# A graph convolution kernel: layer 1's dense matrices of 128 nodes by half of the sources, in 39, 16 and 12 groups

### What is the reference?

```python
def _gcn_conv(x, src, dst, ew, W, b, n_nodes):
    xW = x @ W
    deg = segment_sum(ew, dst) + 1.0
    dinv = where(deg > 0, rsqrt(deg), 0.0)
    norm = dinv[src] * ew * dinv[dst]
    agg = segment_sum(norm[:, None] * xW[src], dst)
    agg = agg + (dinv * dinv)[:, None] * xW
    return agg + b
h1 = relu(_gcn_conv(layernorm(x), src, dst, ew, W1, b1, n))
h2 = relu(_gcn_conv(h1, src, dst, ew, W2, b2, n))
x = x + h2
x = x + moe(layernorm(x))       # 8 experts, top 2, gelu
```

### What does the change do?

Each matrix now has 128 nodes by half of the sources (49 blocks), so that every part is built and multiplied in two pieces, one after the other. The three parts hold 39, 16 and 12 groups, 67 in place of 46, which leaves 325 gathered groups in layer 1 in place of 346. Every tile is built twice, once for each piece, with a key of 196 columns in place of 392: a source of the other half gets a key that no column has. Three tiles go to a round and four blocks, `to_matrix` follows in the round of its `outer`, the one-hot factors have four buffers in place of two, and the row buffers are four in place of six. Layer 1 has 100 slots in place of 99. The test of whether the tiles fit their matrices is worked out in another way, earlier.

```diff
-DENSE = (27,11,8)
+DENSE = (39,16,12)
-DW = 65
-KW = WT * NB
-TB = 6
+DW = 128
+PIECES = 2
+HB = NB // PIECES
+KW = WT * HB
+HOT = 4
+TB = 4
-NS1 = 99
+NS1 = 100
-RATE = 3
+TILES = 3
+BLOCKS = 4
...
-    for groups in DENSE:
-        tile_at += range(n, n + groups * GT)
-        n += groups * GT + 1
-        block_at += [n + b // RATE for b in range(NB)]
-        n = block_at[-1] + 1
-        sum_at.append(n)
-        n += 3
+    for p, groups in enumerate(DENSE):
+        for c in range(PIECES):
+            tiles += [(p, c, t) for t in range(FIRST[p] * GT, FIRST[p + 1] * GT)]
+            tile_at += [n + t // TILES for t in range(groups * GT)]
+            n = tile_at[-1] + 1
+            block_at += [n + b // BLOCKS for b in range(HB)]
+            n = block_at[-1] + 1
+            sum_at.append(n)
+            n += 1
...
-    rows_in = [front[0], front[1], hS2[:, 0:D], hS2[:, D:2 * D], x2, work[:, 5 * D:6 * D]]
+    rows_in = [x2, free, hS2[:, 0:D], hS2[:, D:2 * D]]
...
-            pe.matmul(psY[b % 2][:, 0:KW], low_s[b % 2], key_s[b % 2], start=True, stop=True).then_inc(s_outer, 1)
+            pe.matmul(psY[b % 2][:, 0:KW], low_s[b % HOT], key_s[b % HOT], start=True, stop=True).then_inc(s_outer, 1)
...
-                m = pe.matmul(psY[k][:, 0:DW], rows_in[j % TB][:, k * P:(k + 1) * P], mat[:, b:b + (DW - 1) * NB + 1:NB],
-                              start=b == 0, stop=b == NB - 1)
+                m = pe.matmul(psY[k][:, 0:DW], rows_in[j % TB][:, k * P:(k + 1) * P], mat[:, b:b + (DW - 1) * HB + 1:HB],
+                              start=b == 0, stop=b == HB - 1)
...
         def hot(b):
-            wait(v, s_outer, b - 1)
-            v.tensor_scalar(low_s[b % 2], iota[:, :], low_t[:, b:b + 1], None, ALU.is_equal)
-            v.tensor_scalar(key_s[b % 2], iota_k, key_t[:, b:b + 1], ewT[:, b:b + 1], ALU.is_equal, ALU.mult).then_inc(s_hot, 1)
+            _, c, t = TILE[b]
+            wait(v, s_outer, b - HOT + 1)
+            v.tensor_scalar(low_s[b % HOT], iota[:, :], low_t[:, t:t + 1], None, ALU.is_equal)
+            v.tensor_scalar(key_s[b % HOT], iota_k, key_t[c][:, t:t + 1], ewT[:, t:t + 1], ALU.is_equal, ALU.mult).then_inc(s_hot, 1)
...
                 add(q, bases[PER[i] - 1 - r])
+                for b in built:
+                    to_matrix(b, places[b - built[0]])
                 if q + R < NG1:
                     selection(q + R)
                 if s and r == 1:
                     linear(0, s)
                     hidden1(s)
-                for b, n in enumerate(TILE_AT):
-                    if n + 1 == q:
-                        to_matrix(b, places[b - built[0]])
```

More of the change, by code:

```diff
@@ L64 @@
 NG1 = CUM[NI]
-NS1 = 99
+NS1 = 100
 NSL = max(NS1, NI)
-RATE = 3
-assert NG1 == NG - GD and GD < NI and ND <= D and KW <= 512 and NS1 >= NI and GD <= GQ
+TILES = 3
+BLOCKS = 4
+assert NG1 == NG - GD and GD < NI and KW <= 512 and NS1 >= NI and GD <= GQ and PIECES * HB == NB and TILES <= HOT
 assert NB % 2 == 0 and NG * GE >= NEDGE and FULLC == GC - 1 and R * GT == 16 and NI == NB == YS * (NI // YS) == 2 * NS and NG == NS * SG == GQ * QG and QG == GC
 def dense_places():
-    tile_at, block_at, sum_at, n = [], [], [], R
-    for groups in DENSE:
-        tile_at += range(n, n + groups * GT)
-        n += groups * GT + 1
-        block_at += [n + b // RATE for b in range(NB)]
-        n = block_at[-1] + 1
-        sum_at.append(n)
-        n += 3
-    return tile_at, block_at, sum_at
-TILE_AT, BLOCK_AT, SUM_AT = dense_places()
+    tiles, tile_at, block_at, sum_at, n = [], [], [], [], R
+    for p, groups in enumerate(DENSE):
[7 more added lines that the diff above has]
+            n += 1
+    return tiles, tile_at, block_at, sum_at
+TILE, TILE_AT, BLOCK_AT, SUM_AT = dense_places()
 assert SUM_AT[-1] < NG1 - R
@@ L110, in build @@
     accT = accbuf[:, :].rearrange("p (k n) -> p k n", k=KD)
-    first_edge, final_edge = accT[:, 0, 0:PAD], accT[:, 1, 0:PAD]
+    first_edge = accT[:, 0, 0:PAD]
     valid = accbuf[0:1, PAD + NP:PAD + NP + 2 * P][:, 0:2 * NSL].rearrange("o (l s) -> o l s", l=2)
     small = accbuf[0:1, KD * ACCW - P:KD * ACCW]
+    resb = sb("resb", [P, 2 * D])
+    past = resb[:, 0:ND]
+    out_of = sb("out_of", [P, 2])
     wbuf = sb("wbuf", [P, 2 * NEXP * KD * D])
@@ L146, in build @@
     assert at[0] <= 4 * GW and GC * OC <= GC * 2 * OH
[L147 to L150, removed]
+    mat = wbuf[:, 0:DW * HB]
+    at[0] = DW * HB
+    key_s = [behind(KW) for u in range(HOT)]
+    low_s = [behind(P) for u in range(HOT)]
     iota_k = behind(KW)
@@ L171, in build @@
     hS2 = work[:, 8 * D:10 * D]
-    rows_in = [front[0], front[1], hS2[:, 0:D], hS2[:, D:2 * D], x2, work[:, 5 * D:6 * D]]
+    rows_in = [x2, free, hS2[:, 0:D], hS2[:, D:2 * D]]
+    low_t, key_t = work[:, 5 * D:5 * D + ND], [work[:, 8 * D - ND:8 * D], past]
+    assert 2 * ND <= 3 * D
     assert len(rows_in) == TB
@@ L233, in build @@
     yS = xS
-    past = xS[0][:, 0:ND]
     unread = [t.rearrange("p (k n) -> p k n", k=KD) for t in (xS[1][:, :], b2_s[-1][:, :])]
     h1, h1T = tok, tokS[0]
-    res = [sb(f"res{u}", [P, D]) for u in range(2)]
+    res = [resb[:, u * D:(u + 1) * D] for u in range(2)]
     rw_s, b1_r = res[0][0:NEXP, :], res[1][0:NEXP * KD, 0:P]
-    low_t, key_t = res[0][:, 0:ND], res[1][:, 0:ND]
     st1 = sb("st1", [P, 6])
@@ L266, in build @@
     wide = [*part, *psH]
-    ps_first, ps_final = psT[:, 64:64 + ND], psT[:, D:D + ND]
+    ps_first, ps_out = psT[:, 64:64 + ND], psT[0:1, 64 + ND:64 + ND + P]
     def sums_of(l, n):
@@ L539, in _ @@
         pool.tensor_copy(first_edge, ident[:, 0:1].broadcast_to([P, P])).then_inc(s_edges, 1)
-        pool.tensor_copy(final_edge, ident[:, P - 1:P].broadcast_to([P, P])).then_inc(s_edges, 1)
         for t in range(NS):
@@ L736, in _ @@
             if k == NI:
-                act.wait_ge(s_dense, PH)
+                act.wait_ge(s_dense, PH * PIECES)
                 act.dma_start(w1_s, ew1.rearrange("e (k p) n -> p e k n", p=P)).then_inc(s_experts, 16)
@@ L827, in _ @@
             if t == SB:
-                pe.wait_ge(s_edges, 2)
+                pe.wait_ge(s_edges, 1)
                 pe.wait_ge(s_edgeC, 1)
-                pe.matmul(ps_first, first_edge, relT[:, 0:ND], start=True, stop=True)
-                pe.matmul(ps_final, final_edge, relT[:, 0:ND], start=True, stop=True).then_inc(s_ends, 1)
+                pe.matmul(ps_first, first_edge, relT[:, 0:ND], start=True, stop=True).then_inc(s_ends, 1)
+            if t == NS - 2:
+                pe.wait_ge(s_past, 1)
+                pe.transpose(ps_out, out_of[:, 0:1], ident[:, :]).then_inc(s_past, 1)
             if t + 2 < NTR:
@@ L1022, in outer @@
             wait(pe, s_mat, b - 1)
-            pe.matmul(psY[b % 2][:, 0:KW], low_s[b % 2], key_s[b % 2], start=True, stop=True).then_inc(s_outer, 1)
+            pe.matmul(psY[b % 2][:, 0:KW], low_s[b % HOT], key_s[b % HOT], start=True, stop=True).then_inc(s_outer, 1)
         def dense(j):
-            p, b = divmod(j, NB)
+            b = j % HB
             if b == 0:
-                pe.wait_ge(s_mat, FIRST[p + 1] * GT)
+                pe.wait_ge(s_mat, sum(place <= BLOCK_AT[j] for place in TILE_AT))
             pe.wait_ge(s_rowsin[j % TB], (j // TB + 1) * 16)
             for k in range(KD):
-                m = pe.matmul(psY[k][:, 0:DW], rows_in[j % TB][:, k * P:(k + 1) * P], mat[:, b:b + (DW - 1) * NB + 1:NB],
-                              start=b == 0, stop=b == NB - 1)
+                m = pe.matmul(psY[k][:, 0:DW], rows_in[j % TB][:, k * P:(k + 1) * P], mat[:, b:b + (DW - 1) * HB + 1:HB],
+                              start=b == 0, stop=b == HB - 1)
             m.then_inc(s_block, 1)
@@ L1185, in tables @@
             link(v.tensor_scalar(tbase[:, :], rows[0:1, 1, :], float(PAD), None, ALU.add))
[L1186 to L1189, removed]
             d0 = rows[0:1, 2, 0:ND]
@@ L1192, in tables @@
                                  rows[0:1, 1, 0:GD].unsqueeze(2).broadcast_to([1, GD, GT]), ALU.add))
-            begins, fits = small[:, 0:PH], small[:, PH:2 * PH + 1]
+            begins, fits, low = small[:, 0:PH], small[:, PH:2 * PH + 1], small[:, 2 * PH + 1:3 * PH + 1]
             for p in range(PH):
                 v.tensor_copy(begins[:, p:p + 1], d0[:, FIRST[p] * GT:FIRST[p] * GT + 1])
-            link(v.tensor_tensor(rows[0:1, 1, 0:ND], ps_final[0:1, :], relT[0:1, 0:ND], ALU.subtract))
-            link(v.tensor_reduce(fits[:, PH:PH + 1], rows[0:1, 1, 0:ND], axis=AX.X, op=ALU.max))
-            link(v.tensor_scalar(fits[:, PH:PH + 1], fits[:, PH:PH + 1], float(WT - 1), None, ALU.is_le))
+            v.wait_ge(s_past, 2)
+            link(v.tensor_reduce(fits[:, PH:PH + 1], ps_out, axis=AX.X, op=ALU.max))
             for p in range(PH):
                 tiles = slice(FIRST[p] * GT, FIRST[p + 1] * GT)
[L1201 to L1204, removed]
+                link(v.tensor_scalar(d0[:, tiles], d0[:, tiles], begins[:, p:p + 1], None, ALU.subtract))
```

(51 more changed lines are left out.)

### Where does the old version spend its time?

The page is one execution under the profiler, slowest core; times in us unless marked ns, Lnnn a source line. Parts: engine busy times, 40 slices in busy tenths (PEclk is TensorE's granted clock), DMA queues, the critical chain, the costliest instruction groups (busy, mean ns, idle before and its releaser), DMA issues.

```text
span 4267.8 us, 77490 instructions
## 1 busy us (share of the span) xinstructions
PE 3800.7 (89%) x25852; PEld 3503.5 (82%) x25853; DVE 2705.3 (63%) x9240; ACT 817.6 (19%) x2536; POOL 2867.4 (67%) x3015
## 2 busy tenths in 40 slices
PE   7768777888778878876699999999999999999999
PEld 7456666777667767866699999999999999999999
DVE  7745555324542452232388888888888888888887
ACT  4400000000000000000122222222222222222222
POOL 3077777756776676677577666666766666766663
PEclk9978989878888887788799999999999999999999
DMA  6443333444345435533433333333333333333332
GB/s 153 121 110 114 113 114 113 149 143 127 111 141 165 128 111 162 153 112 112 135 115 116 110 107 108 109 109 110 109 107 108 109 108 110 109 107 107 108 109 59
DMA packets 277054, 503.64 MB, mean 118 GB/s; under 512 B 62040, under 2 KB 181019, under 8 KB 276654
## 3 DMA queue, kind: packets, MB, share of 16 engines
q0 software_dynamic: 141696, 387.11, 31.7%
q1 hardware_dynamic: 127050, 105.43, 7.9%
q10 hardware_dynamic: 7908, 6.06, 0.6%
HBM read 459.56 MB, written 38.80 MB: 117 GB/s over the span
## 4 chain that ended last, share of the span: by engine, by line
PE 65%; POOL 20%; issue 8%; DMA 5%; DVE 1%; ACT 1%; SPq 1%; ACTq 0%; DVEq 0%; POOLq 0%
PE part L962 19%; POOL msg L575 19%; PE psH L947 16%; PE psY L956 16%; PE psY L1031 4%; PE psH L962 3%; DMA work<-ytab 2%; PE psG L893 1%; DMA msg<-ytab,srcT 1%; PE psG L912 1%; DMA ytab<-msg 1%; PE psT L937 1%; POOL sel L546 1%; PE psY L823 1%; PE psT L929 1%
## 5 line engine op out<-in xcount | busy, mean ns | idle before, releaser
L575 POOL DMA_INDIRECT msg<-ytab,srcT x2952 | 2817.6, 954 | 1270.8 <-issue 806.3
L962 PE MATMUL part<-sel,msg 128*128 128x96 f32 x9056 | 1161.4, 285 | 148.3 <-DMA msg<-ytab,srcT 148.3
L962 PEld LDWEIGHTS part<-sel,msg 128*128 128x128 f32 x9056 | 1137.2, 203 | 182.5 <-DMA msg<-ytab,srcT 125.7
L947 PEld LDWEIGHTS psH<-work,wbuf 128*128 128x128 f32 x6272 | 808.4, 192 | 35.4
L956 PE MATMUL psY<-wbuf,work 128*128 128x256 f32 x3136 | 822.2, 385 | 0.0
L947 PE MATMUL psH<-work,wbuf 128*128 128x128 f32 x6272 | 811.1, 275 | 0.0
L1345 DVE TENSOR_SCALAR sel<-iota,relT,ewT 128x96 f32<-128x96 f32 x2952 | 778.9, 342 | 2.1 <-ACT accbuf L657 1.2
L712 ACT ACTIVATE work<-psH,b_s 128x128 f32<-128x128 f32 x1568 | 491.0, 364 | 1407.7 <-PE psH L947 1407.7
L962 PEld LDWEIGHTS psH<-sel,msg 128*128 128x128 f32 x2752 | 438.4, 248 | 165.2 <-DMA msg<-ytab,srcT 150.7
L956 PEld LDWEIGHTS psY<-wbuf,work 128*128 128x128 f32 x3136 | 535.7, 191 | 40.6 <-ACT work L712 0.3
L962 PE MATMUL psH<-sel,msg 128*128 128x96 f32 x2752 | 448.8, 334 | 128.1 <-DMA msg<-ytab,srcT 128.1
(11 more groups left out here) (231 smaller groups left out, 2685.9 us busy)
## 6 DMA issues: line engine op xcount, KB each, us to landing
msg<-ytab,srcT POOLq DMA_INDIRECT x2952
work<-ytab SPq DMA_DIRECT2D x294, 128.0 KB, 3.4
ytab<-xS SPq DMA_DIRECT2D x100, 128.0 KB, 3.0
ytab<-msg SPq DMA_DIRECT2D x98, 128.0 KB, 1.8
xS<-in_x SPq DMA_DIRECT2D x98, 128.0 KB
out<-res SPq DMA_DIRECT2D x98, 128.0 KB
accbuf<-in_x SPq DMA_DIRECT2D x97, 128.0 KB, 2.8
wbuf<-in_L_ffn_w ACTq DMA_DIRECT2D x2, 2048.0 KB, 11.5
```

The source lines that it names most:

```text
L575: pool.indirect_dma_start(msg[:, r * GT + j, :], None, ytab[l], bass.IndirectOffsetOnAxis(ap=srcT[:, g * GT + j:g * GT + j + 1].bitcast(U3 ...
L947: mm = pe.matmul(psH[e % 2][:, m * P:(m + 1) * P], w1_s[:, e, k, m * P:(m + 1) * P], tokS[s.u][:, k, :], start=(k == 0), stop=(k == KD - 1))
L962: m = pe.matmul(slot[:, h * W:(h + 1) * W], msg[:, tile0 + j, h * P:(h + 1) * P], sel[:, sel0 + j, :], start=(j == 0), stop=(j == GT - 1))
```

### How long did it take before?

| what | value |
|---|---|
| time, median of 3 runs | 4270.37 us (4269.81 to 4271.15) |
| the profiled execution: time, span | 4269.71 us, 4267.8 us |
| mean granted TensorE clock | 0.917 |
| TensorE matmul busy | 3800.7 us (89%) |
| VectorE busy | 2705.3 us (63%) |
| GpSimd busy | 2867.4 us (67%) |
| GpSimd's gathers, both layers | 2952, 2817.6 us busy, 954 ns each |
| outer products (L1023), block products (L1031): busy | 190.3 us, 211.4 us |

### What was predicted before the run?

GpSimd's gathers were taken to set layer 1's pace away from dense blocks. The terms, -105 + 48 + 27 + 12 + 5, summed to -13 us, giving 4255 us, range 4205 to 4305.

### Faster or slower?

Slower: a run takes 295.6% more time than it did.

The changed kernel takes 16895.61 us (median of 10 runs, 16890.22 to 16907.94) against 4272.22 us before: 3.956 times as long, 95% interval 3.952 to 3.960. The profiled execution spans 16891.8 us.

The account below looks back on a forecast made before the run.

Parts of the forecast that it names:

- the hundredth slot: End of layer 1: one slot more than the 99 of before, priced at 5 us.
- The stated way to slower: Layer 1's tile rounds: VectorE's chain takes 5.5 us, 0.5 over the gathers in 180 rounds, ending about 4320 us; slower overall 0.34.
- 84 gathers fewer: Layer 1: 21 gathered groups removed, 84 GpSimd gathers at 1.25 us each, saving 105 us.
- block stretches: Layer 1's rounds with dense blocks: loss against the gathers 145 us, before about 97, so 48 us back.
- piece ends: Layer 1's dense parts: three more ends, each with a clear of the matrix, cost some 12 us.
- start: Before layer 1's first gather: the sum held no term for any change here.
- The gathers as the pace of layer 1: Layer 1 away from dense blocks: GpSimd's indirect gathers set the pace, 1.25 us each, 5.0 us a group of four.
- VectorE in tile rounds: Layer 1's tile rounds: three narrower tiles bring VectorE to about 4.4 us; 0.15 us lost over 180 rounds, 27 us.
- A block record of 128 columns: TensorE in block stretches: hardly more than a 65-column record's 0.18 us busy, bound by its weight load.

### Why was the prediction wrong?

The prediction said 4255 us, 13 less than before, within 4205 to 4305. The changed kernel took 16895.61 us.

**The main cause: one slot too few.** Layer 1 finishes at most one block of 128 nodes in a slot, and only once all groups of the block have been added; else the slot stands idle. The dense groups hold the lowest-numbered nodes and count as added only when the last gathered group is, in the 98th slot. With 46 dense groups these are the nodes up to 172, with 67 those up to 364. Counted from the sorted destinations, 96 blocks are finished by the 97th slot before, and two are left for the 98th and 99th; after the change 94 are, and four are left, for the 98th to the 101st. The change gives 100 slots, the kernel's own test then finds 97 blocks finished, and its flag sends every engine through the general path: loops that gather every group again and work out every block again, in both layers. The count of 97 is worked out from the destinations and was not read from the chip; the runs turn at the slot and at the group that it names. With 101 slots alone the changed kernel took 4232.23 us, 0.9912 of before (0.9896 to 0.9929). With 98 slots in place of 99 the kernel before took 16808.8 us. With 100 slots and nine groups in the third part the changed kernel took 4238.06 us, with ten 16872.31 us.

**Where the 12,661 us are.** Between the profiled spans with 100 and with 101 slots (16891.8 and 4230.5 us): the first gather comes at 1244.7 us in place of 227.2, since the degrees of the nodes are worked out again from all edges (838.6 us of TensorE's busy time at that one line), 1018 us. Between layer 1's last plain gather and layer 2's first one 5004 us pass in place of 41: 67 dense groups one at a time at 14.7 us, 325 others at 9.3 to 9.4 us, then 98 blocks in 935 us, 4963 us more. Behind layer 2 come another 3.7 ms of gathers, of which nothing is multiplied, and 3.0 ms of blocks with their experts, 6682 us (16891.8 less 8012.8, less the 2197 us that layer 2 takes with 101 slots). Together 12,663, which accounts for it.

**The step that failed.** The sum took for granted that the program stays on the path that the trace of before shows. It priced the hundredth slot at 5 us and never asked what 100 slots have to cover. The diff showed that a slot count was changed with the groups, the profile's page showed 99 slots for 98 blocks, room for one idle slot, and the kernel before already has the scan that counts finished blocks (`taken`) and the flag. The destinations' law, 12500 times a square, is in the reference. The count could have been made from those alone, with no time measured. The stated way to slower (VectorE's chain in tile rounds, 4320 us) was the wrong rival: a price in rounds, where the danger was a branch.

**The sum itself, read where the plain path is taken (101 slots).** The profiled spans differ by 37.3 us, where the prediction had 13:

| term | forecast | with 101 slots |
|---|---|---|
| 84 gathers fewer, 1.25 us each | -105 | -105 |
| block stretches, tile rounds and piece ends, against the gathers' pace | +48 +27 +12 | +41 |
| slots at the end of layer 1 | +5 | +12 (two more slots) |
| start | 0 | +15 |
| layer 2 | 0 | 0 |

- The gathers as the pace of layer 1: right. 1300 gathers at 1.25 us are 1625 us, and layer 1's gathers took 1766 us; before they took 1830 us for 1384, 1730 us at that pace. The losses are 141 and 100 us. They differ by 41 us; from 400 to 1900 us GpSimd's waits for TensorE's sums rose by about as much, from 108.5 to 153.5 us.
- VectorE in tile rounds, 27 us: nothing. It was busy 4.2 us a round, as forecast (4.4), and the gathers kept 5.0 us a round. TensorE's 118 us of waits for it lay beneath that pace. The Trainium skill's page "Perfetto Trace Analysis" (Identifying the Most-Contended Engine) takes the engine with the highest occupancy for the most contended one (TensorE by its weight loads, not its matmuls). The trace differs: in a tile stretch VectorE was busy 50 of 60 us, TensorE's weight loads 42 and GpSimd 45.7, and yet GpSimd's gathers set the pace, for 0.30 us of issue stood between any two of them.
- A block record of 128 columns, taken to cost hardly more than the 0.18 us of 65 columns: it cost 0.243 us (285.5 us for 1176), so 74 us of TensorE's time were missed. The stretches lost less than forecast all the same: the stall for the blocks' rows fell from 75.0 to 43.1 us, and TensorE's granted clock rose from 0.74 to 0.91 in a steady block stretch. How much each gave back was not tried apart.
- The start, priced at nothing: 14.6 us. VectorE has one new wait of 11.7 us there, inside the edge loop, for a copy by ScalarE; that it makes up most of the 14.6 was not tried.
- The drain of layer 1 came to 28.1 us with 99 slots, 33.3 with 100 (nine groups in the third part) and 40.3 with 101, so 5 to 7 us a slot.

### What carries over to other kernels?

Where a kernel picks its path at run time from its data, the first question on a change of tiling is whether the test still holds, before any time is summed: list the conditions behind the flag, evaluate each on the inputs for the new sizes, and note how much reserve the old sizes had. A count of steps that must cover a fixed amount of work is such a condition, and moving work out of the steps (here, groups into matrices) can raise it. A result far beyond any price in the sum, with lines in the profile that did not run before, points to a branch taken and not to a slower stage.

### What did the runs show of the hardware?

- TensorE's granted clock was 0.50 of full, the lower of its two levels (1.2 GHz), in the second passes' gathering (from 3900 to 7050 us, when it was busy 33.30 of 3150 us), and stayed at 0.50 in the 970 us of blocks of layer 1 though it was busy 531 us there; in layer 2's first pass, 2150 busy of 2160 us, it was 0.99. In the trace of before the tile stretch from 420 to 480 us had 0.93 and the same kind of stretch with three tiles a round 1.00. The Trainium skill's page "TensorE: Matmul & The Clock Gate" (Part 1: The HAM clock gate) gives the clock gate these two levels. The trace agrees where it has 0.50 and 1.00; a figure between them, such as 0.74 or 0.93, is the mean of a stretch.
- A gather cost the same 945 to 955 ns whether its indices lay ready or were copied by a DMA just before. GpSimd's 4.6 us of idle time before each group made the loop 9.3 us a group in place of 5.0; in it the last gather lands (2.7 us from issue in the median) and the next indices are copied (1.7 us).
